# Layer-norm row statistics taken at the residual add instead of in a pass of their own

**Profiler page.** How to read it: one execution, slowest core, us unless ns; L and a number is a source line. 1 busy time by engine, 2 the same in 40 slices (tenths; PEclk the granted TensorE clock), 3 DMA queues, 4 the chain that set the end, 5 groups by cost and what they waited for, 6 DMA issues and landing times.

```text
span 2637.2 us, 75795 instructions
## 1 busy us (share of the span) xinstructions
PE 1960.7 (74%) x28615; PEld 1516.9 (58%) x28615; DVE 1709.9 (65%) x3927; ACT 1325.6 (50%) x3412; POOL 853.1 (32%) x652
## 2 busy tenths in 40 slices
PE   0365889888898923965856758887875848899995
PEld 0233778777787812422345435555553747799984
DVE  3955778767776857768677548998986542233344
ACT  0264656555565611367552439999995322233331
POOL 0800445444444514035520001111110318533367
PEclk9687999999999965988988979999998669999998
DMA  5133222212222260000000452222232424344455
GB/s 148 49 116 108 52 52 43 52 37 53 51 47 44 47 188 32 0 0 0 0 0 20 151 139 33 36 33 47 32 48 58 124 53 118 79 92 91 92 106 151
DMA packets 383203, 173.00 MB, mean 66 GB/s; under 512 B 218060, under 2 KB 378342, under 8 KB 382694
## 3 DMA queue, kind: packets, MB, share of 16 engines
q1 hardware_dynamic: 376806, 152.39, 25.4%
q0 software_dynamic: 6144, 16.79, 2.2%
HBM read 87.56 MB, written 62.42 MB: 57 GB/s over the span
## 4 chain that ended last, share of the span: by engine, by line
PE 41%; issue 15%; DVE 15%; POOL 11%; ACT 10%; SPq 3%; DMA 3%; DVEq 1%; POOLq 1%; ACTq 0%
PE psum L1971 6%; PE psum L749 6%; PE psum L733 5%; ACT weights L1151 4%; PE psum L761 3%; PE psum L1983 3%; PE psum L1417 2%; PE psum L1361 2%; PE psum L791 2%; POOL xs_dr L1865 2%; PE psum L256 2%; POOL job_yg L1874 2%; DVE masked_scores L1192 2%; POOL ff_a L1335 2%; POOL xh L1882 2%
## 5 line engine op out<-in xcount | busy, mean ns | idle before, releaser
L685 POOL TENSOR_TENSOR weights<-weights,recip 128x1024 f32<-128x1024 f32 x128 | 242.5, 1895 | 365.6 <-DVE recip L873 365.6
L837 ACT ACTIVATE weights_t<-psum 128x512 f16<-128x512 f32 x256 | 139.6, 595 | 277.5 <-PE psum L761 277.3
L1151 ACT ACTIVATE weights<-masked_scores,negmax 128x256 f32<-128x256 f32 x512 | 254.2, 507 | 22.9 <-DVE negmax L1198 22.9
L867 DVE TENSOR_REDUCE negmax<-psum 128x4 f32<-128x1024 f32 x128 | 156.7, 1224 | 137.3 <-PE psum L749 137.2
L827 ACT ACTIVATE weights<-psum,negmax 128x256 f32<-128x256 f32 x512 | 236.1, 487 | 7.7 <-DVE negmax L867 7.7
L1082 PE MATMUL psum<-ident,weights 128*128 128x128 f32 x1024 | 158.7, 289 | 56.6 <-DVE weights_t L1210 55.3
L733 PE MATMUL psum<-k_pairs,q_blocks 96*32 96x256 f16 x4096 | 152.0, 290 | 56.4 <-issue 43.7
L1192 DVE CUSTOM_DVE_ANT_0 masked_scores<-psum,mask_kept 128x256 f32<-128x256 f32 x512 | 185.3, 418 | 11.6 <-PE psum L1072 10.9
L1971 PE MATMUL psum<-job_xt,xwg 128*128 128x256 f16 (+1 forms) x1278 | 177.2, 276 | 17.8 <-DMA job_xt<-x_parts 10.0
L1361 PE MATMUL psum<-xq_t,wu_t 128*128 x576 | 143.0, 407 | 62.9 <-DVE amax_new L1617 46.4
L1882 POOL TENSOR_TENSOR xh<-xh,xh 128x512 f16<-128x512 f32 (+1 forms) x142 | 128.4, 914 | 189.2 <-ACT xh L2028 188.0
(11 more groups left out here) (293 smaller groups left out, 4458.8 us busy)
## 6 DMA issues: line engine op xcount, KB each, us to landing
xs_dr<-zeros SPq DMA_DIRECT2D x6, 1664.0 KB, 14.4
y_dr<-job_y SPq DMA_DIRECT2D x39, 256.0 KB, 2.5
cin<-in_ctx SPq DMA_DIRECT2D x18, 512.0 KB, 3.9
v_b<-v_dr SPq DMA_DIRECT2D x36, 256.0 KB, 3.1
q_dr<-q_part SPq DMA_DIRECT2D x64, 128.0 KB, 1.9
v_dr<-vo SPq DMA_DIRECT2D x16, 512.0 KB, 2.8
k_dr<-k_part SPq DMA_DIRECT2D x64, 128.0 KB, 1.9
q_blocks<-q_dr SPq DMA_DIRECT2D x108, 64.0 KB, 2.7
```

The costliest lines, as they stand in the source:

```text
L685: nc.gpsimd.tensor_tensor(t["w"][n % NW][:, :, :], t["w"][n % NW][:, :, :], t["recip"][:, n % 2, :].unsqueeze(2).broadcast_to((P, GC, S)), ...
L1151: ins = nc.scalar.activation(t["w"][n % NW][:, g, :], src, ACT.Exp, bias=t["negmax"][:, n % 2, g:g + 1], accum_out=t["sums"][bb][:, g, col ...
```

**Starting point.**

- median of three runs: 2641.33 us (2640.24 to 2644.92)
- profiled execution, its span: 2639.05 us, 2637.2 us
- busy: PE, DVE, ACT, POOL: 74%, 65%, 50%, 32% of the span
- `bn_stats` (L138), whole kernel: x128, median 0.406 us each
- `bn_aggr` (L142), whole kernel: x128, median 0.148 us each
- chain that ended last, by engine: PE 41%, issue 15%, DVE 15%, POOL 11%, ACT 10%

**Reference program.**

```python
def _layernorm(x, axis=-1, eps=1e-05):
    m = jnp.mean(x, axis=axis, keepdims=True)
    v = jnp.var(x, axis=axis, keepdims=True)
    return (x - m) / jnp.sqrt(v + eps)

x = x + _L0_xattn_ref(_layernorm(x), ctx_1024, ...)   # attention with relative positions
x = x + _L0_ffn_ref(_layernorm(x), ...)               # quantised feed-forward, 256 -> 768 -> 256
x = x + _L1_xattn_ref(ctx_1024, ctx_1024, _layernorm(x), mask, ...)   # 16 heads, masked
x = x + _L1_ffn_ref(_layernorm(x), ...)               # 8 experts, 2 of them per row, and a shared one
```

**Modification.** The statistics of the second projection and of the experts are no longer taken at the head of those stages: `stats_there=True` leaves only the aggregation there. The feed-forward's last pass takes `bn_stats` of a chunk's four tiles right behind the add that makes them, and the second attention takes those of a batch's two tiles right behind its add. In both places DVE first waits for its own add. Nothing is said to PE any later than before: the semaphores of the adds are raised ahead of the statistics.

```diff
-            def vector(dve):
+            def vector(dve, stats_there=False):
+                if stats_there:
+                    aggregate(dve)
+                    return
                 with dve.Fori(0, NT // 4, 1) as t:
                     for j in range(4):
                         ins = nc.vector.bn_stats(stats[:, t * 4 + j, :], x_sb[:, t * 4 + j, :])
                     ins.then_inc(stats_done, 1)
                 dve.wait_ge(stats_done, NT // 4)
+                aggregate(dve)
+
+            def aggregate(dve):
                 for t in range(NT):
                     ins = nc.vector.bn_aggr(mv[:, t, :], stats[:, t, :])
                 ins.then_inc(mv_done, 1)
...
# second attention, add of a batch; x_stats is a new semaphore of the stage
                     ins.then_inc(fc_added, 1)
+                    dve.wait_ge(fc_added, it * 2 + n // NC + 2)
+                    for m in range(2):
+                        i = (it * 2 + n // NC) * 2 + m
+                        ins = nc.vector.bn_stats(stats[:, i, :], x_sb[:, i, :])
+                    ins.then_inc(x_stats, 1)
...
# feed-forward, last pass, add of a chunk; it too has an x_stats of its own
                     ins.then_inc(d_added, 1)
+                    dve.wait_ge(d_added, n + 3)
+                    for m in range(TS):
+                        ins = nc.vector.bn_stats(stats[:, bass.ds(n * TS + m, 1), :].rearrange("p o s -> p (o s)"),
+                                                 x_sb[:, bass.ds(n * TS + m, 1), :].rearrange("p o d -> p (o d)"))
+                    ins.then_inc(x_stats, 1)
...
-            stats2_v(dve)
+            stats2_v(dve, stats_there=True)
...
-            stats3_v(dve)
+            stats3_v(dve, stats_there=True)
```

More of the change, by code:

```diff
@@ L956, in masked_attention @@
             x_out, zeroed = sem("x_out"), sem("zeroed")
+            x_stats = sem("x_stats1")
             def alloc(stack):
@@ L1260, in quantised_ffn @@
             o_round, o_hi, o_int, d_ps, d_added = sem("o_round"), sem("o_hi"), sem("o_int"), sem("d_ps"), sem("d_added")
+            x_stats = sem("fx_stats")
             x_hi, w_hi = sem("fx_hi"), sem("w_hi")
```

**Effect.** New time over old: 1.0056, so slower.

| | before | after |
|---|---|---|
| median, 8 runs each | 2644.55 us (2640.24 to 2650.06) | 2660.53 us (2651.86 to 2668.31) |
| ratio to before, 95% interval | | 1.0056 [1.0041, 1.007] |
| profiled execution, its span | 2639.05 us, 2637.2 us | 2659.51 us, 2657.8 us |
| busy: PE, DVE, ACT, POOL | 74%, 65%, 50%, 32% | 75%, 64%, 50%, 32% |

A forecast was written before the change was run, and what follows sets the result against it. DVE was taken to set the feed-forward pass's pace in place of PE, and its late maxima to delay ScalarE in the attention. 5.1 + 10.4 - 8.0 = +7.5 us gave 2648.8 us, 2639 to 2657 for 8 times in 10.

The forecast's parts named there:

- the sign: Whole kernel: slower, by +7.5 us; slower by over 0.2% was given a chance of 0.60.
- The feed-forward's loss: Feed-forward's last pass: DVE sets the pace, 0.53 us more for seven chunks, 1.4 us behind the last add; 5.1 us.
- the projection's gain: Second projection's head: ScalarE takes the weights up at 1437.69 us, not 1443.08; about 5.3 us gained.
- The attention's loss: Second attention: statistics ahead of the maxima delay ScalarE, 0.65 us for each of 16 batches; 10.4 us.
- the experts' gain: Experts' head: ScalarE takes the weights up at 2046.87 us, not 2049.59; about 2.7 us gained.
- the price of a batch in the attention: Second attention: two statistics and the wait cost about 0.75 us a batch, counted as 0.65 us.
- the cut to 0.65 us: Second attention: a later maximum delays ScalarE by nearly as much, so 0.65 us a batch, from about 0.75.
- No wait gives it back: Second attention: neither DVE nor ScalarE has another wait to absorb the delay; 0.65 us a batch stays.

**Why the prediction was wrong.**

The prediction had the sign right and half the size: +7.5 us, where the runs show +14.8 us (10.8 to 18.5). It summed four terms: a loss in the feed-forward's last pass, a loss in the second attention, and a gain at each of the two stage heads. The feed-forward's loss and the projection's gain were well sized. The attention's loss was too small, 10.4 us against 14.5, and the experts' gain too large, 2.7 us against 1.8 at the head, and nothing clear of the scatter up to the end.

- **Main cause: the statistics stand ahead of the maxima that ScalarE waits for, in the second attention.** From first scores to last add it took 447.4 us before and 461.9 us after, 14.5 us more. With the statistics moved in the second attention alone the kernel took 1.0062 of the time before; with those moved in the feed-forward's last pass alone, 1.0001. With both moved, but the attention's taken three rounds later, where DVE waited 0.58 us for ScalarE anyway, the attention took 447.5 us and the kernel 0.9997 of the time before.
- **The step that failed is the price of a batch in the attention.** It was put at 0.75 us for two statistics and the wait, then cut to 0.65 us because a late maximum would delay ScalarE only "by nearly as much". A run of 32 statistics takes 0.33 us for each, which leaves about 0.1 us for the wait. The price is 0.90 us, and all of it reaches ScalarE. The delay of the first masked maximum behind the add went from 0.67 to 1.57 us, and a batch inside the loop from 27.31 to 28.21 us. The two statistics themselves hold up the maxima by 0.67 us (1827.23 to 1827.90 us in the trace after), as the run of 32 has it; the other 0.23 us is the start behind the wait for DVE's own add. Neither the 0.1 us for this nor the cut to 0.65 us had a row behind it. ScalarE's idle time for DVE's maxima rose from 21.6 to 33.7 us in 400 us, 12.1 us for 14 batches, or 0.86 us each.
- **What the price leaves of the 14.5 us.** The statistics of fifteen of the sixteen batches stand ahead of the last add: 13.5 us at 0.90. Four of the thirteen batches inside the loop took 28.59 to 28.83 us in place of 28.21, 1.9 us more together; PE's granted clock is 0.94 in them and 1.00 in the others. From the first scores to the first add it was 0.7 us less (42.6 to 41.9 us). That is 14.7 us.
- **No wait gives it back: true for the place chosen, not for the loop.** The prediction said that neither engine has another wait that would take the delay up. Behind the add none does: the wait of DVE for PE stands ahead of it (1.23 us before and after). But the loop has one elsewhere, DVE's wait for ScalarE three rounds on, and that one holds the statistics whole.
- **The feed-forward's last pass was right in kind and close in size.** DVE took over the pace from PE: 8.47 us a chunk (8.41 expected, 7.88 before). First to last add grew by 4.4 us and the tail behind the last add by 1.5 us, 5.9 us against 5.1 expected.
- **The second projection gave back what was expected**: 5.5 us against 5.3. ScalarE starts on the weights when PE has them, not when a square root is done.
- **The experts' head gave back less**: 2.7 us expected. From the last add to ScalarE's start on the first weights it is 21.45 us in place of 23.26, 1.8 us less. The prediction held the weights' time still, but the last group of their multiplications on PE starts 1.1 us later behind the add (20.16 in place of 19.05 us). Why it comes later is open. From the last add to the end of the kernel the profiles with the experts' statistics moved have 608.1 to 612.4 us and those without 610.5 and 613.1, so no gain is clear of the scatter.

The lengths add up: +14.5 in the attention, +4.4 and +1.5 in the feed-forward's pass and tail, -5.5 in the projection, -0.5 behind the attention: +14.4 us, beside the +14.8 us of the runs.

The 0.23 us is not the price of raising a semaphore. The add of a batch is two instructions; the second raises the semaphore in both kernels. In the trace before, the second starts 0.34 us behind the first, which raises none, and the first maximum starts 0.33 us behind the second. The Trainium skill, VectorE: DVE Perf Modes, section "The DRAIN you can't avoid", states that eight copies on VectorE take the same time with a semaphore after each as with one after the last. The trace agrees. What costs is the wait: without one the next DVE instruction starts 0.67 us after the add's start; with one, 0.78 us in the unrolled end of the loop (2024.61 to 2025.39 us) and 0.90 us in the loop, where the addresses are worked out in registers.

**What to carry to other kernels.**

A small pass moved into a software pipeline was free here only where the engine that takes it over was waiting for something at that very place. Look up, round by round, which of its idle times are its own slack (here DVE waiting for ScalarE) and which work of it another engine waits for (here the maxima). In this software pipeline the work did not have to stand next to its producer: three rounds later the same work lengthened the attention by 0.1 us in place of 14.5. And a price taken from a dense run of 32 instructions lacks the start behind a wait: 0.67 us for two of them was right, but the wait added 0.23. Take it from the nearest row that has one.

**What was not expected of the hardware.**

- The start behind a wait on the engine's own result cost 0.11 us in unrolled code and 0.23 us in the loop with register addresses, on top of the work. About half of the 0.23 us is there without any waiting: where the statistics stood behind the maxima, 2.4 us after the add, they still started 0.22 us behind the negated maxima (1825.79 to 1826.01 us), against 0.11 us for the instruction that stood there before (1815.21 to 1815.32 us).
- In four batches of the loop after, PE's granted clock fell to 0.50 (1.2 GHz) for a few us (from 1802.2 to 1805.6 us, for one), and those batches took 0.4 to 0.6 us longer. The three profiles with 27.31 us a batch have no such fall inside the loop; the three with longer batches, in which PE idles more, have four, two and one. With one profile of each kernel it is not shown that the longer batches bring them.
- The stretch from the start to the first down multiplication, with the same instructions in all six kernels, ended between 1355.8 and 1363.4 us. One part of such scatter shows in the table: from there to the first add it took 9.6 us before and 11.2 us with the attention's statistics alone moved, where the pass is untouched. In the trace before, PE's granted clock is 0.50 of full speed (1.2 GHz) until 1361.2 us, 2.7 us into the multiplications, and full (2.4 GHz) behind that; in the trace after it is 0.50 until 1368.7 us, 5.3 us into them. PE had idled 24.3 and 24.2 us ahead of them. Those 2.6 us more at half speed make 1.3 us of the 20.6 between the two profiled spans, as from there to the first add it is 10.9 us in place of 9.6; this is the clock, and not the statistics.
